# Rotary halves swapped by DMA inside SBUF, one VectorE multiply over 128 rows, and a new order of the attention stage

## The edit

`raw` and `cross` become two buffers deep, by the parity of the head. From head 1 on, two transfers from SBUF to SBUF copy the two halves of `raw` crosswise into `cross`, and VectorE multiplies all 128 rows of `cross` in place by the sines. Their sign is turned in the other half of the table, so head 0, still multiplied by halves, subtracts instead of adding. SyncE issues the transfers; they stand around its last weight loads. The lists of all four engines for a step are written in a new order.

```diff
-    raw = sb("c_raw", [P, 2, S], F32)
+    raw = sb("c_raw", [P, 2, 2, S], F32)
-    cross = sb("c_cross", [P, 2, S], F32)
+    cross = sb("c_cross", [P, 2, 2, S], F32)
...
+    def swap_head(sp, h, j):
+        if 1 <= h < H1:
+            sp.wait_ge(qk_raw[j], h + 1)
+            for to, frm in ((slice(0, ROT), slice(ROT, P)), (slice(ROT, P), slice(0, ROT))):
+                sp.dma_start(cross[to, h % 2, j, :], raw[frm, h % 2, j, :]).then_inc(qk_swapped[j][h % 2], 16)
...
-        def cross_half(h, j, k, first=False):
-            if c_real(h):
-                cols = columns_of(h, first)
-                to, frm = ((slice(0, ROT), slice(ROT, P)), (slice(ROT, P), slice(0, ROT)))[k]
-                dve.wait_ge((first_raw if first else qk_raw)[j], h + 1)
-                crossed[h, j] = chain.step(dve.tensor_tensor(cross[to, j, cols], raw[frm, j, cols], sinT[frm, cols],
...
+        def cross_part(h, j):
+            if h == 0:
+                cross_first(j, False)
+            elif c_real(h):
+                dve.wait_ge(qk_swapped[j][h % 2], 32 * ((h + 1) // 2))
+                crossed[h, j] = chain.step(dve.tensor_tensor(cross[:, h % 2, j, :], cross[:, h % 2, j, :], sinT[:], ALU.mult))
...
         # VectorE, one step
         for s in range(H1 + 3):
-            maxima(s - 2, 3)
-            invert(s - 2, 0)
-            invert(s - 2, 1)
-            if s - 1 >= 1:
-                low_v(s - 1)
-            low_pT(s - 3, 2)
-            maxima(s - 2, 2)
-            low_pT(s - 3, 3)
+            turn_head(s - 1, 0)
             invert(s - 2, 3)
             turn_head(s - 1, 1)
-            turn_head(s - 1, 0)
             normalize(s - 2, 0)
             normalize(s - 2, 3)
             invert(s - 2, 2)
             normalize(s - 2, 1)
             normalize(s - 2, 2)
-            cross_half(s, 0, 1)
             maxima(s - 1, 1)
+            low_pT(s - 3, 3)
+            maxima(s - 1, 0)
+            cross_part(s, 0)
+            invert(s - 1, 0)
+            invert(s - 1, 1)
+            low_pT(s - 2, 0)
             low_z(s - 3)
-            cross_half(s, 0, 0)
-            cross_half(s, 1, 0)
-            cross_half(s, 1, 1)
-            low_pT(s - 2, 0)
-            maxima(s - 1, 0)
+            if s >= 1:
+                low_v(s)
+            maxima(s - 1, 3)
             low_pT(s - 2, 1)
+            maxima(s - 1, 2)
+            low_pT(s - 2, 2)
+            cross_part(s, 1)
...
         # TensorE, one step
         for s in range(H1 + 4):
+            if s - 1 >= 1:
+                c_project_v(pe, s - 1)
+            transposes(s - 3, 1)
+            scores(s - 2, 3)
             scores(s - 2, 2)
+            transposes(s - 3, 2)
+            project(s, 0)
+            values(s - 3, 0)
+            outputs(s - 4)
+            values(s - 3, 1)
+            project(s, 1)
             transposes(s - 3, 3)
-            values(s - 3, 1)
-            project(s, 0)
-            outputs(s - 4)
+            scores(s - 1, 1)
+            scores(s - 1, 0)
             values(s - 3, 2)
-            scores(s - 1, 1)
+            transposes(s - 2, 0)
             values(s - 3, 3)
-            project(s, 1)
-            transposes(s - 2, 0)
-            scores(s - 1, 0)
-            transposes(s - 2, 1)
-            scores(s - 1, 3)
-            if s >= 1:
-                c_project_v(pe, s)
-            transposes(s - 2, 2)
-            values(s - 2, 0)
...
+        c_swaps(sp, range(1, RAW_FIRST))
         sp.wait_ge(o_done, HIGH_EARLY)
         sp.dma_start(wup_raw[:], d_w1).then_inc(dw_loaded, 16)
         sp.dma_start(ddn_raw[:], d_w2).then_inc(dw_loaded, 16)
+        c_swaps(sp, range(RAW_FIRST, H1))
```

More of the change, by code:

```diff
@@ L1183, in preln_stack @@
     qk_turned = [sem(f"qk_turned{j}") for j in range(2)]
+    qk_swapped = [[sem(f"qk_swapped{j}_{k}") for k in range(2)] for j in range(2)]
     v_ps, v_hi, v_lo = sem("v_ps"), sem("v_hi"), sem("v_lo")
@@ L1268, in cos_part @@
                     pool.wait_ge(qk_turned[j], h)
-                pool.tensor_tensor(turn[:, j, cols], raw[:, j, cols], cosT[:, cols],
+                pool.tensor_tensor(turn[:, j, cols], raw[:, h % 2, j, cols], cosT[:, cols],
                                    ALU.mult).then_inc((first_cos if first else qk_cos)[j], 1)
@@ L1278, in c_pool @@
         for s in range(H1 + 2):
+            cos_part(s - 2, 0)
+            prepare_low(s, 1)
             cos_part(s - 2, 1)
             prepare_low(s, 0)
-            prepare_low(s, 1)
-            cos_part(s - 1, 0)
             if s == 3:
@@ L1286, in c_pool @@
                                    ALU.add).then_inc(c_res_ready, 1)
-            if D_SPLIT_AT <= s - 2 < D_SPLIT_AT + len(SPLIT_D):
-                d_low_weights(pool, s - 2 - D_SPLIT_AT)
-        for i in range(max(0, H1 - D_SPLIT_AT), len(SPLIT_D)):
+            if D_SPLIT_AT < s - 2 < H1:
+                d_low_weights(pool, s - 2 - D_SPLIT_AT - 1)
+        for i in range(H1 - D_SPLIT_AT - 1, len(SPLIT_D)):
             d_low_weights(pool, i)
@@ L1296, in raw_head @@
                 act.wait_ge((first_ps if first else qk_ps)[j], h + 1)
-                if h >= 1:
-                    act.wait_ge(qk_turned[j], h)
-                act.activation(raw[:, j, cols], proj_bank(h, j)[:, cols], ACT.Identity, bias=c_bias[:, 1 - j, h:h + 1],
+                if h >= 2:
+                    act.wait_ge(qk_turned[j], h - 1)
+                act.activation(raw[:, h % 2, j, cols], proj_bank(h, j)[:, cols], ACT.Identity, bias=c_bias[:, 1 - j, h:h + 1],
                                scale=SCALE1 if j == 1 else 1.0).then_inc((first_raw if first else qk_raw)[j], 1)
@@ L1342, in c_scalar @@
         c_high_xT(act, 2)
-        for s in range(H1 + 7):
+        for s in range(H1 + 8):
             high_pT(s - 7, 0)
-            prepare_high(s)
-            high_pT(s - 7, 1)
-            exps(s - 6, 0)
+            high_z(s - 8)
             if s - 5 >= 1:
                 high_v(s - 5)
+            high_pT(s - 7, 1)
+            prepare_high(s)
             high_pT(s - 7, 2)
             exps(s - 6, 3)
+            raw_head(s - 4, 0)
+            exps(s - 6, 2)
+            raw_head(s - 4, 1)
@@ L1352, in c_scalar @@
             high_pT(s - 7, 3)
-            exps(s - 6, 2)
-            raw_head(s - 4, 0)
-            high_z(s - 7)
             exps(s - 5, 1)
-            raw_head(s - 4, 1)
-            if D_SPLIT_AT <= s - 7 + 2 < D_SPLIT_AT + len(SPLIT_D):
-                d_high_weights(act, s - 7 + 2 - D_SPLIT_AT)
+            exps(s - 5, 0)
+            if D_SPLIT_AT <= s - 4 < D_SPLIT_AT + len(SPLIT_D):
+                d_high_weights(act, s - 4 - D_SPLIT_AT)
     def c_vector(dve, chain):
         crossed, inverted = {}, {}
-        def cross_half(h, j, k, first=False):
-            if c_real(h):
-                cols = columns_of(h, first)
-                to, frm = ((slice(0, ROT), slice(ROT, P)), (slice(ROT, P), slice(0, ROT)))[k]
-                dve.wait_ge((first_raw if first else qk_raw)[j], h + 1)
-                crossed[h, j] = chain.step(dve.tensor_tensor(cross[to, j, cols], raw[frm, j, cols], sinT[frm, cols],
-                                                             ALU.mult))
@@ L1372, in cross_part, with cross_first @@
-        def cross_part(h, j, first=False):
-            cross_half(h, j, 0, first)
-            cross_half(h, j, 1, first)
+        def cross_first(j, first):
+            cols = columns_of(0, first)
+            dve.wait_ge((first_raw if first else qk_raw)[j], 1)
+            for to, frm in ((slice(0, ROT), slice(ROT, P)), (slice(ROT, P), slice(0, ROT))):
+                crossed[0, j] = chain.step(dve.tensor_tensor(cross[to, 0, j, cols], raw[frm, 0, j, cols], sinT[frm, cols],
+                                                             ALU.mult))
@@ L1382, in turn_head @@
                     dve.wait_ge(c_scores_ps[NT - 1], h - 1)
-                dve.tensor_tensor(qkT[:, h % 2, j, cols], turn[:, j, cols], cross[:, j, cols],
-                                  ALU.add).then_inc((first_turned if first else qk_turned)[j], 1)
+                dve.tensor_tensor(qkT[:, h % 2, j, cols], turn[:, j, cols], cross[:, h % 2, j, cols],
+                                  ALU.subtract if h == 0 else ALU.add).then_inc((first_turned if first else qk_turned)[j], 1)
         def low_v(part):
@@ L1420, in low_z @@
                                          in1=c_zT[0][:].bitcast(F32), op0=ALU.add, op1=ALU.subtract).then_inc(z_lo, 1)
-        cross_part(0, 0, first=True)
+        cross_first(0, True)
         c_low_xT(dve, 2)
         turn_head(0, 0, first=True)
-        cross_part(0, 1, first=True)
+        cross_first(1, True)
         turn_head(0, 1, first=True)
@@ L1459, in c_consts @@
         chain.step(dve.tensor_scalar(c_bias[:, 0, :], c_bias[:, 0, :], SCALE1, None, ALU.mult))
-        chain.step(dve.tensor_scalar(sinT[ROT:P, :], sinT[ROT:P, :], -1.0, None, ALU.mult))
```

(5 more changed lines are left out.)

## The program it belongs to

```python
Q = jnp.einsum('btc,ncd->btnd', x, W_Q) + b_Q
K = jnp.einsum('btc,ncd->btnd', x, W_K) + b_K
V = jnp.einsum('btc,ncd->btnd', x, W_V) + b_V
# rotary, on the even and odd channels x1, x2 of Q and of K
r1 = x1 * cos - x2 * sin
r2 = x1 * sin + x2 * cos
scores = jnp.einsum('bqnd,bknd->bnqk', Q, K) / math.sqrt(d_head)   # then causal mask, softmax -> probs
z = jnp.einsum('bnqk,bknd->bqnd', probs, V)
out = jnp.einsum('bqnd,ndm->bqm', z, W_O) + b_O
```

## Where the time went without the edit

| | before |
|---|---|
| time, median of 3 runs (lowest to highest) | 430.74 us (428.63 to 432.75) |
| the profiled execution's own time | 431.38 us |
| its span on the slowest core | 429.3 us |
| VectorE (DVE) busy | 355.4 us, 83% |
| TensorE (PE) busy | 334.8 us, 78% |
| ScalarE (ACT) busy | 226.5 us, 53% |
| GpSimd (POOL) busy | 166.2 us, 39% |
| cross multiplies (line 1369), 68 of them | 83.2 us busy, 16% of the span in the chain that ended last |

### One profiled run, no edit

The page is one execution under the profiler, slowest core; times in us unless marked ns, Lnnn a source line. Parts: engine busy times, 40 slices in busy tenths (PEclk is TensorE's granted clock), DMA queues, the critical chain, the costliest instruction groups (busy, mean ns, idle before and its releaser), DMA issues.

```text
span 429.3 us, 6991 instructions; the slowest of 8 cores (424.8 to 429.3 us)
## 1 busy us (share of the span) xinstructions
PE 334.8 (78%) x2310; PEld 275.8 (64%) x2310; DVE 355.4 (83%) x834; ACT 226.5 (53%) x541; POOL 166.2 (39%) x141
## 2 busy tenths in 40 slices
PE   0301776779889699686978889988889899969996
PEld 0101553568789699554766667776678788856786
DVE  3798898476775946789899999999999999965786
ACT  1181998857524442464545655645535455762652
POOL 2399930000000422238335454344553363342253
PEclk9965898789999999889999999999999999999999
DMA  7899100000000000920000005000000000000001
GB/s 141 273 333 287 32 2 1 2 1 2 2 0 2 2 1 18 301 77 2 0 2 0 2 0 189 8 2 0 2 0 2 0 2 1 2 2 1 0 2 50
DMA packets 6147, 18.68 MB, mean 44 GB/s; under 512 B 1368, under 2 KB 2784, under 8 KB 5472
## 3 DMA queue, kind: packets, MB, share of 16 engines
q1 hardware_dynamic: 6112, 18.23, 14.1%
HBM read 17.71 MB, written 0.52 MB: 42 GB/s over the span
## 4 chain that ended last, share of the span: by engine, by line
DVE 55%; PE 30%; issue 6%; ACT 6%; DMA 1%; DVEq 0%; ACTq 0%
DVE c_cross L1369 16%; PE bank L1085 5%; DVE c_pT L1413 4%; PE bank L1474 4%; DVE c_qkT L1383 3%; DVE c_nmax L1396 3%; DVE c_probs L1408 3%; PE bank L1566 3%; DVE a_nmax L664 3%; PE bank L1113 3%; PE bank L1538 2%; PE bank L1889 2%; PE bank L1583 2%; ACT a_probs L593 2%; DVE c_v L1390 2%
## 5 line engine op out<-in xcount | busy, mean ns | idle before, releaser
L1232 POOL TENSOR_TENSOR c_w_lo<-c_w_raw,c_high 128x512 fp32r<-128x512 f32 x32 | 50.1, 1585 | 96.1 <-ACT c_high L1226 96.1
L1369 DVE TENSOR_TENSOR c_cross<-c_raw,sinT 64x512 f32<-64x512 f32 (+2 forms) x68 | 83.2, 1240 | 4.9 <-ACT c_raw L1299 3.3
L1269 POOL TENSOR_TENSOR c_turn<-c_raw,cosT 128x512 f32<-128x512 f32 (+2 forms) x34 | 47.0, 1385 | 100.2 <-ACT c_raw L1299 100.2
L1316 ACT ACTIVATE c_probs<-bank,c_nmax 128x256 f32<-128x256 f32 (+1 forms) x64 | 34.0, 532 | 53.4 <-DVE c_nmax L1396 53.4
L1538 PE MATMUL bank<-c_qkT 128*128 128x256 f32 (+3 forms) x128 | 46.5, 446 | 2.4 <-ACT c_probs L1316 2.4
L1553 PE MATMUL bank<-ident,c_probs 128*128 128x128 f32 x160 | 28.7, 279 | 25.0 <-DVE c_pT L1413 24.7
L1474 PE MATMUL bank<-c_xT,c_high 128*128 128x512 f32 (+2 forms) x144 | 44.9, 397 | 2.3 <-DVE c_v L1390 1.8
L1566 PE MATMUL bank<-c_pT,c_v 128*128 128x512 f32 (+2 forms) x192 | 44.4, 342 | 0.0
L593 ACT ACTIVATE a_probs<-bank,a_nmax 128x128 f16<-128x128 f32 (+1 forms) x64 | 33.5, 530 | 13.0 <-DVE a_nmax L664 12.8
L1553 PEld LDWEIGHTS bank<-ident,c_probs 128*128 128x128 f32 x160 | 18.6, 142 | 33.6 <-issue 31.5
L1085 PE MATMUL bank<-b_gu_hi,b_xT 128*128 128x352 f32 x128 | 35.4, 338 | 1.2 <-DVE b_hid L941 1.0
(11 more groups left out here) (237 smaller groups left out, 905.2 us busy)
## 6 DMA issues: line engine op xcount, KB each, us to landing
c_w_raw<-in_c SPq DMA_DIRECT2D x2, 4096.0 KB, 23.3
b_gu_raw<-in_b SPq DMA_DIRECT2D x2, 1408.0 KB, 14.7
b_dn_raw<-in_b SPq DMA_DIRECT2D x1, 1664.0 KB, 20.0
d_up_raw<-in_d SPq DMA_DIRECT2D x1, 1024.0 KB, 6.0
d_dn_raw<-in_d SPq DMA_DIRECT2D x1, 1024.0 KB, 8.0
xres<-x SPq DMA_DIRECT2D x1, 512.0 KB, 6.3
out<-xres SPq DMA_DIRECT2D x4, 128.0 KB, 1.9
a_w_in<-in_a SPq DMA_DIRECT2D x1, 384.0 KB, 6.7
```

What stands on the lines that cost most here:

```text
L1232: pool.tensor_tensor(head_low(h)[:, cols], head_raw(h)[:, cols], head_high(h)[:, cols].bitcast(F32), ALU.subtract).then_inc(w_lo, 1)
L1269: pool.tensor_tensor(turn[:, j, cols], raw[:, j, cols], cosT[:, cols], ALU.mult).then_inc((first_cos if first else qk_cos)[j], 1)
L1369: crossed[h, j] = chain.step(dve.tensor_tensor(cross[to, j, cols], raw[frm, j, cols], sinT[frm, cols], ALU.mult))
```

## Forecast, written ahead of the run

VectorE was taken as the limit before, TensorE after, with at most its 1.7 us idleness a head to gain: 1.3 x 15 = 20 us, 430.7 - 20 + 2 = 412.7, say 412 us, range 400 to 425 us.

## On the chip

Change in run time: -3.2%.

The changed kernel takes 416.98 us (median of 4 runs, 416.41 to 417.69), the kernel before beside it 430.51 us. The ratio is 0.9675, 95% interval 0.9637 to 0.9712: faster by 3.2%, 13.5 us. The forecast was 412 us, with 400 to 425 us as the range. Some executions fall in a slower state of the chip; ratios are of the fast ones alone, so that they can differ a little from the quotient of two medians.

The account below looks back on a forecast made before the run.

Parts of the forecast that it names:

- The main cause, as it was forecast: Sixteen-head attention: VectorE falls from 12.95 us a head to below TensorE's 11.4 us, so TensorE becomes the limit.
- its time hidden: Swaps in attention: doubled raw buffers with the new order leave most of a step for each transfer.
- 1.9 us for a swap to land: Swaps in attention, four a head of 128 KB each: a transfer of that size lands in 1.9 us.
- the strongest way to a slower kernel: Loop of projection, swap, multiply, scores: VectorE waits for swaps, 1 us lost in 15 heads, 446 us; slower chance 0.07.
- The step's term: Each attention head: TensorE's 1.7 us of idleness less 0.4 us that remains, a gain of 1.3 us.
- its count: Attention stage: the gain of 1.3 us a head is multiplied by 15 heads, giving 20 us.
- the 2 us for the fill: Ends of the attention pipeline: 2 us taken back for longer fill and drain and swaps queued behind weight loads.
- VectorE's new 8.5 to 10.5 us a head: VectorE in attention: its work falls from 12.95 us a head to between 8.5 and 10.5 us.
- counted for the cross multiply only: New 128-row multiplies on VectorE: 0.64 us for an add of that shape, 1.65 us as bound if meeting GpSimd.
- Swaps queued behind the two weight loads: Swap transfers in attention: queueing behind the two weight loads is part of the 2 us taken back.

## Review

### Why the prediction was right in the sum, and where its terms were not

**The main cause, as it was forecast: VectorE's work for a head fell below TensorE's, and TensorE's idle time went.** VectorE was busy 19.7 of 20 us before; two multiplies over 128 rows took 1.87 us a head where four over 64 rows had taken 5.73 us; the step (the time from one head to the next) fell from 13.1 to 11.2 us, and TensorE shows no idle time in it. That TensorE sets the step now was shown from both sides. With GpSimd's cosine product held back until VectorE had normalized, VectorE idled 1.7 us a step, and yet the first ten heads took 112.7 us against 114.6 us. With one of the three passes of the value and output products left out besides, eight matmuls less a step, the step fell to 10.14 us, by the 1.05 us that these matmuls had taken.

**The swap needs its time hidden, which the forecast granted to the new order.** The forecast took 1.9 us for a swap to land, from a store of the same size, and it took 2.3 us. It named, as the strongest way to a slower kernel, the swap's latency inside the loop, at 446 us. With the swaps in the old order, the multiplies where the old ones stood, just that happened: VectorE waited 23.0 us in 110 us for swaps and the kernel took 456.3 us. With only the two multiplies moved ahead of the adds that use them, it took 413.4 us, a step of 11.15 us. And in the new order the swap is what makes the gain: without it the kernel took 472.5 us against 417.0 us with it, and with GpSimd held back in both, 433.7 us against 407.6 us. So the swap with its multiply placed later is enough for the gain, and the new order matters here as one way to place it.

That the old order needs the swap for this was not shown. The four 64-row multiplies took 5.73 us in the kernel before, beside GpSimd, and 2.8 us where they stood clear of it. At the later place of the old order GpSimd stood idle for 3.7 us, and VectorE had 1.6 us a step to spare against the 1.5 us that they would take more than the swapped pair. So moving them there, without a swap, might have brought much of the gain; no run tried it.

**The step's term was too small, its count too large.** The attention stage changed here is the third of the four layers, not the second as the forecast says. The forecast was 1.3 us a head in 15 heads, 20 us: all of TensorE's 1.7 us of idle time less 0.4 us. All of it went and a little more, 1.9 us a head; but only in ten steps, 16.5 us. The last five were already at 11.5 to 6.8 us before, at the end of the pipeline, and gave 2.2 us. Reading one step in the middle and multiplying by the number of heads was the error; that the two sizes erred against each other, 18.7 us against 20, was luck. The account on the median core is 18.7 us less 4.8 us for the fill, and 1.3 us from an earlier start and a shorter tail: 15.3 us by the unrounded spans. The slowest core, which sets the time, kept some 2 us less of it.

**The step of the forecast that failed is the 2 us for the fill, and with it VectorE's new 8.5 to 10.5 us a head.** The fill (from the first rotated head to the first output) cost 4.8 us more than before, and VectorE's work for a head was 11.0 us (19.62 of 20 us, in steps of 11.18 us). Both have one cause that the forecast counted for the cross multiply only: VectorE's products of SBUF operands are held up while GpSimd runs. The old multiplies paid that price; in the new order the normalizing (the probabilities times the reciprocals of their sums) pays it, 2.78 us for a pair that takes 0.68 us undisturbed. In the full pipeline VectorE had the room. In the fill TensorE waits for that normalizing, 3.2 and 3.0 us, and runs at a granted clock of 0.50 in the 5 us after the first. Holding GpSimd's product until the normalizing is over brought the fill from 37.5 to 29.8 us and the kernel to 407.6 us. Swaps queued behind the two weight loads, a reason of the forecast for its 2 us, cost little: in the run after, VectorE waited for such a swap on one of eight cores, 3.1 us, and that core is not the slowest. Two more waits for a swap, 1.8 and 3.0 us on two cores, lie in the fill.

The Trainium skill, "SBUF — State Buffer", section "Who interferes with whom", has the mechanism: VectorE and GpSimd share one pair of SBUF ports, `tensor_scalar` can enter a mode that takes it, and whichever of the two comes second "fully blocks". The trace agrees: the normalizing pair that began at 269.37 us ended at 272.15 us, 0.3 us after GpSimd's second product. The same section says that a VectorE instruction with two SBUF inputs contends with a GpSimd instruction that reads SBUF; the 64-row multiplies agree, 3.50 us for a pair beside GpSimd and 1.40 us without. With the swaps in the old order and the multiplies moved, a normalizing pair that began at 279.69 us, ahead of GpSimd's product at 279.92 us, kept its 0.68 us, and the product took 1.59 us where others took 1.28 us: which of the two began first mattered.

### What to carry to other kernels

When an engine at 98% is relieved, ask for the next limit before adding up what was removed: here 3.9 us a step less of multiplies bought 1.9 us a step. A transfer inside SBUF that replaces engine work was worth nothing here until its consumer stood later than its landing; moving two instructions decided between 456 and 413 us. Instructions of VectorE and GpSimd that slow each other are to be placed apart in time; a change of order moves such a collision to another instruction, so look for what now runs beside GpSimd. And before work is replaced, ask what it would cost where nothing holds it up: of the 5.73 us that the four old multiplies took, about half was the collision.

### What the runs showed of the hardware

- A multiply over 64 rows costs as much as one over 128 rows of the same 512 columns: 0.7 us in the pairs clear of GpSimd against 0.68 us. Beside GpSimd the first took 1.65 us (3.50 us for a pair), the second 1.19 us, and 1.49 us with the swaps in the old order.
- A pair of normalizing multiplies, of 128 and of 512 columns, was slowed about fourfold, more than the others of these rows: 2.78 us against 0.68 us.
- A subtraction that reads one operand from PSUM kept its time: the low part of `c_pT` over 512 columns took 0.67 us at 274.69 us, beside a GpSimd product of 274.04 to 275.79 us, and 0.69 us where none ran.
- After an idle time of 3.2 us in the fill TensorE's granted clock was 0.50 in a stretch of 5 us; in the kernel before, an idle time of 3.2 us that ended at 199.7 us on the same core was followed by a clock of 1.00. What tells the two apart was not tried.
